# Convolution stack of an eight-block kernel: the transfers of the next stages are issued after the convolution parameters have landed, and 16 more unread products run around the input projection

### What is the reference?

```python
def _forward(x, Win, bin, ln1_w, ln1_b, phz_re, phz_im, lc_re, lc_im, sc_lin, ln2_w, ln2_b, W1, b1, W2, b2, lnl_w, lnl_b, Wout, bout):
    h = jnp.einsum('blv,dv->bld', x, Win) + bin

    def body(h, p):
        l1w, l1b, pr, pi, lr, li, scl, l2w, l2b, w1, b1_, w2, b2_ = p
        y = jax.nn.silu(layernorm(h, l1w, l1b))
        y = sconv(y, pr + 1j * pi, lr + 1j * li)
        h = h + y * scl
        y = layernorm(h, l2w, l2b)
        y = jax.nn.silu(jnp.einsum('bld,fd->blf', y, w1) + b1_)
        y = jnp.einsum('blf,df->bld', y, w2) + b2_
        return (h + y, None)
    h, _ = jax.lax.scan(body, h, xs)
    h = layernorm(h, lnl_w, lnl_b)
    return jnp.einsum('bld,vd->blv', h, Wout) + bout
...
x = _layernorm(x + _L1_ffn_ref(x, ...), axis=-1)
x = _layernorm(x + _L2_attn_ref(x, ...), axis=-1)
x = _layernorm(x + _L2_ffn_ref(x, ...), axis=-1)
x = _layernorm(x + _L3_attn_ref(x, ...), axis=-1)
```

### What was edited?

One wait is added on SyncE, between the issue of the four parameter transfers and `load_ahead`: it holds until the three transfers rows, packed and high have landed. The helper `keep_busy` is moved ahead of the input projection, and called twice more: with 8 products before TensorE's wait for the input weights, and with 8 after the projection, before its wait for the constants. Neither call waits for anything or is waited for; they write bank 3, which nothing else uses at that time.

```diff
@@ -1107,6 +1107,7 @@
                 sp.dma_start(rows[:, :, :], a["C_rows"].partition_broadcast(P)).then_inc(loaded, 16)
                 sp.dma_start(packed[:, KC * LOW:], a["C_packed"][:, KC * LOW:]).then_inc(loaded, 16)
                 sp.dma_start(high[:, :], a["C_high"]).then_inc(loaded, 16)
+                sp.wait_ge(loaded, LOADS)
                 load_ahead(sp)
 
             @block.gpsimd
@@ -1155,6 +1156,13 @@
 
             @block.tensor
             def _(pe):
+                def keep_busy(times):
+
+                    for _ in range(times):
+                        nc.tensor.matmul(ff_bank[0][:, 0:256], c.ident[:, :], rot.wave[:, 0, 0:256],
+                                         start=True, stop=True)
+
+                keep_busy(8)
                 pe.wait_ge(in_loaded, 16)
                 for t in range(NT):
                     for k in range(KC):
@@ -1162,12 +1170,6 @@
                                                c.x_feat[:, k, t * P:(t + 1) * P], w_in[:, k, :],
                                                start=k == 0, stop=k == KC - 1)
                 ins.then_inc(h_in, 1)
-
-                def keep_busy(times):
-
-                    for _ in range(times):
-                        nc.tensor.matmul(ff_bank[0][:, 0:256], c.ident[:, :], rot.wave[:, 0, 0:256],
-                                         start=True, stop=True)
 
                 def transposes(n):
 
```

### What does the profiler show before the change?

How to read it: one execution, slowest core, us unless ns; L and a number is a source line. 1 busy time by engine, 2 the same in 40 slices (tenths; PEclk the granted TensorE clock), 3 DMA queues, 4 the chain that set the end, 5 groups by cost and what they waited for, 6 DMA issues and landing times. The chain is left out here.

```text
span 1439.8 us, 14790 instructions
## 1 busy us (share of the span) xinstructions
PE 1294.9 (90%) x5410; PEld 853.0 (59%) x5410; DVE 745.1 (52%) x1297; ACT 431.1 (30%) x717; POOL 151.4 (11%) x208
## 2 busy tenths in 40 slices
PE   7999998799799999983887788989999998799998
PEld 4787665344578787772665343444454443488876
DVE  5222323484676645414576555877777632433264
ACT  2222211120311214200322112146666666221141
POOL 0000000000294000001111022001011114000000
PEclk9999999799899999975998799989999999899999
DMA  7110000730355530022000010000000000112000
GB/s 313 45 44 0 0 0 7 322 146 1 131 198 197 197 109 0 1 73 87 0 0 0 0 44 1 0 1 2 1 2 3 2 3 1 45 66 81 7 23 37
DMA packets 18072, 78.83 MB, mean 55 GB/s; under 512 B 2946, under 2 KB 3586, under 8 KB 15843
## 3 DMA queue, kind: packets, MB, share of 16 engines
q1 hardware_dynamic: 18018, 78.13, 14.8%
HBM read 75.76 MB, written 2.10 MB: 54 GB/s over the span
## 5 line engine op out<-in xcount | busy, mean ns | idle before, releaser
L373 PE MATMUL psum<-L_ffn_x,L_ffn_w_up 128*128 128x512 f32 x1152 | 264.3, 391 | 3.1 <-DVE L_ffn_hidden L502 3.1
L373 PEld LDWEIGHTS psum<-L_ffn_x,L_ffn_w_up 128*128 128x128 f32 x1152 | 217.0, 189 | 50.2 <-DVE L_ffn_hidden L502 5.0
L1830 DVE TENSOR_REDUCE mqa_top<-psum 128x1 f32<-128x512 f32 (+3 forms) x304 | 186.1, 657 | 57.4 <-PE psum L1656 37.7
L1749 ACT ACTIVATE mqa_prob<-psum 128x512 f32<-128x512 f32 x288 | 159.8, 601 | 85.7 <-PE psum L1674 84.5
L390 PE MATMUL psum<-L_ffn_wd,L_ffn_part_h 128*128 128x512 f32 x600 | 142.7, 399 | 7.0 <-DVE L_ffn_wd L298 7.0
L1674 PE MATMUL psum<-mqa_stack,mqa_keys 100*128 100x512 f32 x288 | 132.8, 476 | 4.8 <-DMA mqa_stack<-mqa_rows 3.5
L390 PEld LDWEIGHTS psum<-L_ffn_wd,L_ffn_part_h 128*128 128x128 f32 x600 | 114.9, 193 | 32.0 <-DVE L_ffn_part_h L289 7.8
L1645 PE MATMUL psum<-mqa_keys,mqa_stack 96*128 96x512 f32 (+1 forms) x256 | 107.3, 438 | 2.3 <-DVE mqa_top L1830 1.0
L373 PE MATMUL psum<-L_attn_x,L_attn_w_up 128*128 128x512 f32 x456 | 105.4, 393 | 3.9 <-DVE L_attn_hidden L502 3.9
L373 PEld LDWEIGHTS psum<-L_attn_x,L_attn_w_up 128*128 128x128 f32 x456 | 86.6, 190 | 22.5 <-issue 4.3
L1674 PEld LDWEIGHTS psum<-mqa_stack,mqa_keys 100*128 100x128 f32 x288 | 55.3, 196 | 72.1 <-ACT mqa_prob L1749 62.6
(11 more groups left out here) (247 smaller groups left out, 1716.3 us busy)
## 6 DMA issues: line engine op xcount, KB each, us to landing
L_ffn_stage<-in_L_w SPq DMA_DIRECT2D x25, 768.0 KB, 6.3
L_ffn_z_int<-in_L_z SPq DMA_DIRECT2D x14, 768.0 KB, 4.3
L_ffn_s_all<-in_L_s SPq DMA_DIRECT2D x14, 768.0 KB, 6.1
lora_wo<-in_L_wo SPq DMA_DIRECT2D x8, 1024.0 KB, 8.6
L_attn_stage<-in_L_w SPq DMA_DIRECT2D x10, 512.0 KB, 3.6
L_attn_w_down<-in_L_down SPq DMA_DIRECT2D x1, 2560.0 KB, 24.3
x_feat<-in_x_feat SPq DMA_DIRECT2D x2, 1024.0 KB, 7.2
x_tok<-in_x_tok SPq DMA_DIRECT2D x1, 2048.0 KB, 18.8
```

Of the source, the lines that this page charges most:

```text
L373: ins = nc.tensor.matmul(bank[half][:, :], w_up[:, slot, w_part, at:at + P], x[:, x_part, k, half * HALF:(half + 1) * HALF], start=k == 0 ...
L1749: nc.scalar.activation(prob[:, n % PROBS, :], score_bank[n % 3], ACT.Exp, scale=SCALE)\
L1830: nc.vector.tensor_reduce(top[:, i % 2, lo // HALF, heads[0]:heads[-1] + 1], max_bank[n % 3][:, 0:len(heads) * width] .rearrange("p (h k) ...
```

### How long did it take before?

| | before |
|---|---|
| median of three runs | 1443.9 us |
| profiled execution | 1441.58 us |
| its span | 1439.8 us |
| PE busy | 1294.9 us (90%) |
| DVE busy | 745.1 us (52%) |
| ACT busy | 431.1 us (30%) |
| POOL busy | 151.4 us (11%) |
| mean granted TensorE clock | 0.94 |
| transfers over the span | 78.83 MB, mean 55 GB/s |

### Faster or slower?

Change in run time: -0.25%.

| | before | changed |
|---|---|---|
| median of seven runs | 1443.23 us (1440.12 to 1444.46) | 1439.07 us (1437.77 to 1440.46) |
| ratio, 95% interval | | 0.9975 (0.9963 to 0.9987) |
| profiled execution's span | 1439.8 us | 1438.1 us |
| stage begins (first parameter transfer issued) | 631.27 us | 632.72 us |
| from there to VectorE's first addition | 32.44 us | 27.65 us |

What follows compares the result with a forecast made beforehand. The prediction took the transfer of high, not TensorE, to set the pace: 1443.9 us minus about 5.5 us for later weights on high's engine, with the unread products adding nothing, gives 1438.4 us, range 1432.5 to 1442.5.

Steps and rivals of the forecast that it cites:

- A transfer bounds the stage, not TensorE: After the projection: VectorE's first addition waits for high, with 16.0 us of waiting on the path and nothing else working.
- High hangs on one or very few engines: Parameter load: high sits on one or very few DMA engines; 596,000 bytes at about 27 GB/s need about 22 us.
- The same engine carried later weights meanwhile: While high loads, its engine also carries part of following stages' weights, some 5 to 6 us, which the SyncE wait removes.
- the larger gain: Parameter load: a time towards 1430 us, if high is slow mainly by competition; no chance of its own given.
- The size of the gain: Whole kernel: high lands at about 658 us, which takes about 5.5 us off 1443.9 us.
- Rows on the same engine, hence no gain: Parameter load: rows, a 288 KB broadcast, shares high's engine; high lands at 665 us, time 1443.9 us; same 0.33.
- The unread products lie off the path: Around the projection: at most 0.741 us each; projection ends by 651 us, 8 more products by 657, before the transposes.
- The delayed weights cost nothing: Following stages: the moved weights land around 700 us, well ahead of the stages reading them at about 790 us or later.

### Why the time came out as forecast, and which step did not

**The main cause.** The kernel is 4.2 us faster because SyncE now holds back ten later transfers, and these no longer slow the one transfer that the stage waits for: the 97-partition parameter tile high (596 KB), which runs on a single DMA engine. From its issue to VectorE's first addition, which waits for it, passed 31.1 us before and 26.3 us after: 4.8 us. Its 97 packets, one for each partition, took 27.0 us before and 22.4 us after: 4.6 us. With the wait on SyncE alone the kernel took 1437.15 against 1441.14 us, 4.0 us less; with the unread products alone it took 1442.14 us, no difference (ratio 1.0006, 0.9994 to 1.0018).

**A transfer bounds the stage, not TensorE: right.** After the change too the addition waited for high; it started at 660.37 us, SyncE's next issue, which waits for the same landing, at 660.36.

**High hangs on one or very few engines: right, and it is one.** In the changed kernel 592 KB moved in 22 us at 26.9 GB/s and a DMA share of 0.06, a sixteenth. Loading it as 96 + 1 partitions, all else as before, brought it in within 7 us and the kernel to 1427.9 us. The Trainium skill, DMA: Bandwidth & Descriptors, section Why a DMA increments its semaphore by 16 and not by 1, states the rule: a transfer is dealt out to the largest number of engines, 16 at most, that divides the slowest dimension of both sides. By that rule 97 partitions, a prime, go to one engine and 96 to sixteen, and the traces agree. The same section says that the engines used are the lowest-numbered, so that transfers spread over sixteen engines also use this one; that agrees with the 0.26 MB which one engine alone still had to move behind high in the kernel before, though the trace doesn't number the engines.

**The same engine carried later weights meanwhile: this step failed.** I had put the 5 to 6 us down to the part of the later transfers that high's engine carried while high was on its way. It carried none of it before high was through. The kernel before has high's 97 packets one behind the other without a gap, and after them, from 664 to 674 us, one engine alone moving 0.26 MB, where a sixteenth of the ten later transfers' 4.46 MB is 0.28 MB. What cost the time is that high's own packets got longer. In the changed kernel each took 0.234 us. Before, 32 of the 97 took 0.251 to 0.580 us, and 30 of these lie in the two stretches in which the other engines moved the later transfers (642 to 651 us at 211 GB/s, 654 to 660 us at 336 GB/s). In the 5 us ahead of them, with 27 GB/s in all, every one took 0.234 us. What the engines compete for then, no run shows. The forecast time came out in spite of this, because it set high's time alone against the 31.1 us read from the trace, whatever filled the difference. Competition was thus real, but small: 4.6 us of 27.0, so the larger gain, which needed high to be slow mainly by competition, did not come.

**The size of the gain: somewhat too large.** I had high landing 25.4 us after its issue (at 658 us) and a gain of 5.5 us, 0.38%. It took 26.3 us, and the gain was 4.8 us in the stage's own time and 4.2 us in the medians, 0.25%. The 22 us for the bytes were right (22.4); too small was the rest, 3.6 us from the issue to the first packet and 0.35 us behind the last, where I had allowed about 3.4 for both.

**Rows on the same engine, hence no gain: wrong as a rival.** This was the strongest way to no change: a broadcast of 288 KB could have kept the same engine busy for 11 us more. But in the changed kernel the stretch with one engine busy held 592 KB, which high alone fills, so rows was spread.

**The unread products lie off the path: right, by another course than I gave.** I had the projection end at about 651 us, 20 us after the stage's start, as slow as before. It ended after 13.6 us: it did run at twice the speed, 7.25 us against 13.92, at a granted clock of 0.94 over that stretch against 0.50. But TensorE then stood idle for 16.5 us, the clock was back at 0.50, and the first transposes took 1.12 us as before. The eight products ahead of it took 6.49 us; I had allowed about 6, but by counting each as one matmul where the profile shows two, so this came near by luck. Only with high spread over sixteen engines did the products pay, because the projection then set the addition: 1421.24 us with them against 1427.9 us without. Of these 6.7 us the profiled executions show 4.9 at the addition and 2.9 at the end.

**The delayed weights cost nothing: right.** The last of them landed at 677.8 us (issued at 667.39, 10.4 us on the way), earlier than the 700 I had put, and over 100 us before they are read.

### What carries over to other kernels?

Look at the size of a transfer's partition dimension before its neighbours: a tile of 97 partitions moved at 26.9 GB/s, the same tile as 96 + 1 was there within 7 us, and that was worth 13.2 us where keeping the neighbours away was worth 4.0. The mark of it in a profile is a stretch with a constant 25 to 31 GB/s and a DMA share of 0.06 while a large transfer is outstanding. Before saying that two transfers share an engine, count what still moves after the first has landed: here one engine's whole part of the later transfers did. Speeding up an engine that waits afterwards anyway shows nothing (ratio 1.0006) until the transfer is mended; then the same products were worth something (medians 6.7 us apart, the ends of the profiled executions 2.9), so a change that measures nothing is worth trying again once the bound has moved.

### What did the runs show of the hardware that I had not expected?

A transfer on one engine was slowed by traffic on the others, although none of it ran on that engine ahead of it: high's packets of 6144 bytes took 0.234 us each while nothing else moved, and up to 0.580 us while the core moved 211 to 336 GB/s.

One transfer on one engine also held up the issuing of others. In the kernel before SyncE stood at the issue of one 256 KB transfer for 7.41 us and needed from 632.97 to 661.5 us for ten issues; with high in two transfers the ten issues took 5.2 us (635.30 to 640.47). First and last of the long ones, kernel before:

```profile
634.00 7.41 SPq L848 DMA_DIRECT2D two_high<-in_L_high  x1
...
655.28 6.24 SPq L1462 DMA_DIRECT2D mqa_bo<-in_A_bo  x1
```

In the kernel before TensorE did the projection's 64-column products for 13.9 of 14.2 us, and the granted clock stayed at 0.50 throughout. With eight unread products of 256 columns ahead of the projection it rose, and stayed up through the same projection: in the kernel with the products alone the transposes ahead of them, at 629.02 us, still took 1.12 us as at half clock, and the stretch from 637 to 650 us had a clock of 1.00.

```profile
629.02 1.12 PE L134 MATMUL psum<-ident,x_tok 128*128 128x128 f32 x4 [2.83 <-DVE x_tok L102]
...
637.00:650.00 13.00, 10.50 (x79) 9.73 (x78) 0.00 (x0) 0.00 (x0) 0.00 (x0) 1.00 0.46 144
```
